# One attention group, one table load and one copy moved in the gate stage of an eight-core two-layer kernel

**Profile.** How to read it: one execution, slowest core, us unless ns; L and a number is a source line. 1 busy time by engine, 2 the same in 40 slices (tenths; PEclk the granted TensorE clock), 3 DMA queues, 4 the chain that set the end, 5 groups by cost and what they waited for, 6 DMA issues and landing times.

```text
span 3783.5 us, 80064 instructions; the slowest of 8 cores (3767.8 to 3783.5 us)
## 1 busy us (share of the span) xinstructions
PE 3528.6 (93%) x26144; PEld 1737.6 (46%) x26492; DVE 2256.5 (60%) x3625; ACT 2307.7 (61%) x5481; POOL 912.5 (24%) x900
## 2 busy tenths in 40 slices
PE   5998878799999999999999999999999999998898
PEld 3444434345444544445444554445444454443443
DVE  5887555266753866457753767537753667538752
ACT  4984467454785658755776558855787547854130
POOL 2124021340203401242103401043113402034112
PEclk8569989999999999999999999999999999999999
DMA  9769789953436343363335443363334533362445
GB/s 273 257 203 146 187 150 170 205 190 108 139 108 206 134 135 118 134 207 112 135 118 196 145 139 125 103 232 108 135 120 164 186 112 135 112 208 94 145 150 200
DMA packets 98558, 590.37 MB, mean 156 GB/s; under 512 B 11120, under 2 KB 11120, under 8 KB 47984
## 3 DMA queue, kind: packets, MB, share of 16 engines
q1 hardware_dynamic: 79056, 495.02, 39.3%
q0 software_dynamic: 19104, 90.20, 11.5%
HBM read 597.76 MB, written 58.72 MB: 174 GB/s over the span
## 4 chain that ended last, share of the span: by engine, by line
PE 72%; DVE 10%; DMA 7%; issue 5%; ACT 3%; POOL 1%; DVEq 0%; ACTq 0%; SPq 0%; POOLq 0%
PE ps L656 11%; PE ps L673 10%; PE ps L542 10%; PE ps L506 10%; PE ps L308 6%; PE ps L325 6%; PE ps L577 5%; DMA ring<-wb 4%; PE ps L365 3%; PE ps L561 2%; PE ps L519 2%; PE ps L643 2%; PE ps L291 2%; ACT E L735 2%; PE ps L625 2%
## 5 line engine op out<-in xcount | busy, mean ns | idle before, releaser
L735 ACT ACTIVATE E<-ps,mcols 128x512 bf16<-128x512 f32 x2048 | 1378.0, 685 | 460.6 <-PE ps L325 446.3
L542 PE MATMUL ps<-ring,H 128*128 128x512 fp8e4 x2048 | 471.6, 383 | 33.2 <-DVE xA L1199 16.9
L673 PE MATMUL ps<-ring,H 128*128 128x512 bf16 x1973 | 456.9, 382 | 18.1 <-DMA ring<-wb 14.2
L656 PE MATMUL ps<-H,ring 128*128 128x512 bf16 x1966 | 455.8, 381 | 13.6 <-DMA ring<-wb 9.4
L506 PE MATMUL ps<-xqT,ring 128*128 128x512 bf16 x2007 | 443.3, 380 | 5.3 <-DVE qpk L982 2.0
L308 PE MATMUL ps<-qpk 64*128 64x512 bf16 x2048 | 408.9, 407 | 14.1 <-ACT E L735 10.3
L735 ACT ACTIVATION_READ_ACCUMULATOR E<-ps,mcols 128x1 f32 x2048 | 415.2, 203 | 0.0
L325 PEld LDWEIGHTS ps<-V,E 128*128 128x128 bf16 x8192 | 291.9, 101 | 247.7 <-issue 246.1
L325 PE MATMUL ps<-V,E 128*128 128x64 bf16 x8192 | 363.8, 200 | 9.0 <-DVE raw L956 7.7
L1603 DVE TENSOR_TENSOR H<-tmp 128x512 bf16<-128x512 f32 x256 | 176.6, 690 | 297.3 <-ACT tmp L925 297.2
L1678 POOL TENSOR_TENSOR tmp<-tmp 128x512 f32<-128x512 f32 x248 | 316.1, 1275 | 111.2 <-ACT tmp L864 96.5
(11 more groups left out here) (206 smaller groups left out, 4521.0 us busy)
## 6 DMA issues: line engine op xcount, KB each, us to landing
ring<-wb SPq DMA_DIRECT2D x330, 1024.0 KB, 5.0
ring<-w SPq DMA_DIRECT2D x192, 512.0 KB, 3.3
wb<-wc POOLq DMA_DIRECT2D x30, 1024.0 KB, 31.3
H<-wl SPq DMA_DIRECT2D x12, 2048.0 KB, 13.9
out<-xA POOLq DMA_DIRECT2D x32, 512.0 KB, 4.0
xA<-x POOLq DMA_DIRECT2D x28, 512.0 KB, 5.6
x<-wl SPq DMA_DIRECT2D x5, 2048.0 KB, 13.6
xA<-wl SPq DMA_DIRECT2D x5, 2048.0 KB, 12.5
```

The lines of the kernel that those rows point to most:

```text
L542: ins = e.matmul(pss[i][:], hqT[p][:, fb * 256 + i * 128:fb * 256 + i * 128 + 128], ring8[w % RING][:, (fb % 8) * 512:(fb % 8) * 512 + 512 ...
L656: ins = e.matmul(ps[:], ring[w % RING][:, (fb % 4) * 1024 + k * 128: (fb % 4) * 1024 + k * 128 + 128], ymT[:, k * 512:(k + 1) * 512], star ...
L673: ins = e.matmul(pss[i][:], kkT[:, fb * 512 + t * 128:fb * 512 + t * 128 + 128], ring[w % RING][:, (fb % 8) * 512:(fb % 8) * 512 + 512], s ...
L735: e.activation(out=E[:, es + 512 * a:es + 512 * a + 512], in_=Sps[2 * (s % 2) + a][:], func=AF.Exp, scale=1.0 / 32.0, bias=mcols[:, 2 * pr ...
```

**Timings so far.**

| what | before |
|---|---|
| time, median of 3 runs | 3782.01 us (3780.33 to 3782.53) |
| time of the profiled execution | 3785.03 us |
| its span, slowest core | 3783.5 us (all cores 3767.8 to 3783.5) |
| mean granted TensorE clock, by core | 0.959 to 0.962 |
| TensorE busy | 3528.6 us, 93% |
| ScalarE busy | 2307.7 us, 61% |
| VectorE busy | 2256.5 us, 60% |
| chain that ended last | 72% TensorE, 10% VectorE, 7% DMA, 5% issue, 3% ScalarE |
| table loads at the gate's tangent (line 918) | 8, of 1.28 us each |

**Computes.**

```python
# x: (16, 2048, 1024) f32
# layer 0
xn = layernorm(x)
q  = (xn @ wq.T + bq).reshape(16 heads, ...)           # q = k = v
a  = softmax(q @ q.T / 32) @ q                         # per head, 64 wide
x  = x + (a @ wu.T + bu) + bitlinear(gelu(bitlinear(xn, w1)), w2)
# layer 1
xn = layernorm(x); xp = shift(xn)
k, v, r = mix(xn, xp) @ Wk, @ Wv, sigmoid(@ Wr)
x1 = xn + (r * wkv(k, v)) @ Wo                          # output product
yn = layernorm(x1); yp = shift(yn)
kk = square(relu((0.5 * yn + 0.5 * yp) @ Wfk))
rr = sigmoid(yn @ Wfr)                                  # gate
x  = x + x1 + rr * (kk @ Wfv) + (dequantised xn @ (ternary - 1) + bias)
```

**Modification.** Three things. (1) Unit 73, the second unit of the gate, is no longer followed by an attention step; every later step comes one entry later in `steps`, and the last, which followed unit 139, now follows unit 141. (2) At unit 66, in the output product, ScalarE computes one tangent of 128 x 1 into a new tile `tab`, which nothing reads. (3) After unit 71 VectorE first takes the attention step, with its copy of a quarter, and then the mix of the first half (`y_mix(c, 0)`), where it was the other way round.

```diff
--- before.py
+++ after.py
@@ -79,6 +79,7 @@
     e2 = sb("e2", [128, 2], BF16)
     cols = sb("cols", [128, NCOL], F32)
     ewc = sb("ewc", [128, 8], F32)
+    tab = sb("tab", [128, 8], F32)
     zc = sb("zc", [128, 256], F32)
     zs = sb("zs", [128, 64], F32)
     zi = sb("zi", [128, 64], F32)
@@ -178,7 +179,7 @@
     steps = []
     for u in range(144):
         lo = steps[-1].stop if steps else 0
-        now = (0 if u < 8 else u % 2 or lo >= 65) + more.get(u, 0)
+        now = (0 if u < 8 or u == 73 else u % 2 or lo >= 65) + more.get(u, 0)
         steps.append(range(lo, min(NGRP, lo + now)))
 
     DIRECT = range(10, 14)
@@ -906,6 +907,8 @@
                         after(c, 40)
                     after(c, 36 + q)
             for u in range(60, 72):
+                if u == 66:
+                    e.activation(out=tab[:, c:c + 1], in_=cols[:, 0:1], func=AF.Tanh)
                 after(c, u)
             for un in range(8):
                 p, hf, i = un // 4, (un // 2) % 2, un % 2
@@ -1426,10 +1429,12 @@
             if u in (70, 74):
                 for k in range(2):
                     y_evac(c, (u - 70) // 4, k)
-            if u in (71, 74):
-                y_mix(c, (u - 70) // 4)
+            if u == 74:
+                y_mix(c, 1)
             for s in sched(c, u):
                 step(c + 1, s)
+            if u == 71:
+                y_mix(c, 0)
 
         def prep(k):
```

**Predicted.** TensorE, busy 93% of the span, was taken as the bound. Waits and clock of 2.0 + 1.1 + 1.2, against about 1.3, plus the late 1.1, made 4.1 us a chunk, 29 us over seven: 3753 us, range 3744 to 3770.

**After the run.** The edit saved 0.69% of the run time.

| what | before | after |
|---|---|---|
| time, median of 5 runs | 3782.53 us | 3758.53 us |
| ratio of the times | | 0.9931, 95% interval 0.9915 to 0.9947 |
| profiled execution, slowest core's span | 3783.5 us | 3756.9 us |
| spans of the cores | 3767.8 to 3783.5 us | 3732.5 to 3756.9 us |
| TensorE busy | 93% | 94% |

The kernel became 24.0 us faster, 0.7%.

A forecast was written before the change was run, and what follows sets the result against it.

The forecast's parts named there:

- the clock term: Gate, behind the 2.0 us wait: matmuls slowed by a granted clock of 0.65 over 4.5 us, counted as 1.2 us a chunk.
- The gate's three waits: Gate, each chunk: TensorE's waits of 2.0 us (tangent) and 1.1 us (copy) go; one of about 1.3 us for normalisation comes.
- The late wait: Late output stage: the transposes' 1.1 us wait for VectorE's normalised quarter goes, as its copy leaves the same unit's evacuation.
- The group costs its own time elsewhere: End of the chunk: the moved attention group costs its 1.15 us of TensorE there, so the sum holds only waits.
- the end of the copy's wait: Gate: the 1.1 us wait for the quarter's copy goes because its reader comes a pair of units later.
- The way to the other side: Later units: copies behind VectorE work, two 2 us waits a chunk with 1.2 us clock dips, 45 us lost, 3798 us; slower 0.03.

**Why the prediction was right, and where its sizes were off.**

**The outcome and its main cause.** The kernel became faster, 3782.5 to 3758.5 us, because TensorE waited less for ScalarE's queue in the gate and no longer for VectorE's at the end of the output stage. In each of the seven chunks that carry attention for the next one, the gate's part is worth 2.6 us, of which 1.7 are idle time and 0.5 are clock that was lost behind it, and the output stage's part 1.2 us. Forecast were 29 us, measured 24; the direction, the range and the mechanism of the waits held, and the size of the clock term did not.

**The gate's three waits: right.** The prediction said that TensorE's waits of 2.0 us for the gate's third tangent, which stood on ScalarE behind a table load, a normalisation and four exponentials, and of 1.1 us for a copy on VectorE would go, and that a new wait of about 1.3 us for the normalisation would take their place. After the change the first two are zero (they were 14.0 and 8.1 us in all, mean of the cores) and the third is 13.7 us where it was 3.3 (1.53 us in a gate). That is (14.0 + 8.1 - 10.4) / 7 = 1.7 us a chunk, forecast 1.8.

**The group and the table load each had a part.** The prediction named the two without weighing them. With only the attention group taken out of the gate, the kernel measured 0.9978 of before; with only the load and the copy moved, 0.9979; with all, 0.9931. With the group still there the wait of 2.0 us for the tangent stayed exactly as it was. With the load still there TensorE waited 2.32 us for the normalisation, and in 38 of 48 gates (six chunks on eight cores) lost 1.7 us of clock behind it (22.16 against 20.49 us). In gates whose clock held, the two parts simply add up, 2.86 and 0.79 us against 3.62 for all; what comes on top when both are made is that the clock no longer falls.

**The clock term: mis-sized.** The prediction took 1.2 us of slower matmuls for every chunk, from one gate whose granted clock averaged 0.65 over 4.5 us. But of 48 gates before, 29 held the clock at 1.00 and took 23.2 to 23.4 us, and only 19 took 24.5 to 24.7, at a mean granted clock of 0.93: the clock fell in 40% of them, for 1.3 us. That is 19 / 48 x 1.3 = 0.5 us a chunk, 3.6 us in all and not 8.4. The cost of one fall was read rightly; that every chunk pays it was not. These 4.8 us are about the distance between the 29 us forecast and the 24 measured. The Trainium skill, in "TensorE: Matmul & The Clock Gate", Part 1, says of a kernel's start that the number of slow matmuls differs from run to run because the monitor behind the gate runs free. Here, in the middle of a kernel, the same two waits were followed by a fall in 19 gates and by none in 29; whether that is the cause, no run here shows.

**The late wait: right, and a little more.** The prediction estimated that a wait of 1.1 us at the end of the output stage would go, because VectorE's copy of the last quarter would no longer stand behind the emptying of the output tiles in the same unit. With only that slide made, by leaving an attention group out in the output stage, behind unit 117, and not in the gate, the output stage fell from 71.20 to 69.98 us and the kernel took 0.9976 of its time. About a third of the gain is here, 1.2 us a chunk: 1.06 of wait and 0.16 besides.

**The group costs its own time elsewhere: right.** The prediction left the group's work out of its sum, as it only moves to the end of the chunk. The output stage is 71.09 us with it and 69.98 without, at the same place of the last copy: 1.11 us, forecast 1.15.

**The copy ahead of the mix: credited with nothing by name, worth nothing.** The prediction put the end of the copy's wait down to its reader, which comes two units later. So it was: in the changed kernel with the mix put first again, the gate took the same 19.73 us and no wait for the copy came back. Alone in the kernel before, the copy ahead even cost 0.91 us a chunk in the gate.

**The way to the other side did not come.** The prediction's strongest rival was that copies of quarters would slide behind VectorE's quantising passes and make two new waits of 2 us a chunk. In chunk 3 a copy does stand behind two such passes of 1.53 us together, but in chunks 1 to 6 of the 8 cores TensorE never waits for a copy. The hidden layer took 75.25 us against 74.83, and the 0.42 us is a transposition of 8 matmuls that slid there out of the gate.

**The sum.** In the gate 23.86 - 19.73 = 4.13, less the group's 1.11 and the transposition's 0.42, is 2.6 us; with the late 1.2 us it is 3.8 a chunk and 26.7 us for seven. Idle time (3.28 us before, 1.56 after) and clock account for 2.2 of the 2.6; the other 0.4 us lie in TensorE's busy time: in gates whose clock held, it was 1.85 us less, where the group and the transposition cost 1.53 in the stages that took them. Why they took more in the gate stays open. So the forecast of 4.1 us a chunk came nearer than its terms did: 0.7 too much for the clock was made up in part by these 0.4, which no term named. The time measured is that of the slowest core, and 24.0 and 26.7 us cannot be told apart by its interval.

**What to carry to other kernels.**

A wait of the bottleneck engine says which queue held it, and the cure is to be read from everything that stands in that queue ahead of the awaited result: here the load and the group each held TensorE up, and moving the copy alone only exchanged one wait for another. Where optional work is woven in, leave it out at the unit where another engine is full and let it slide; but look at every later place where it then meets other work (here a gain of 1.2 us a chunk), and do not put two such groups closer together than ScalarE can serve them. A clock loss read behind one wait is to be counted over all of them before it goes into a sum.

**What was not expected of the hardware.**

- The same length of wait can be free or dear. With 1.53 us in one piece the clock fell in none of 48 gates, with 2.3 us in one piece in 38, with 1.1 and 2.0 us at a distance of 3.4 us in 19 (in each of the two kernels that have them so), with 1.2 and 2.0 us at 1.05 us in 41, and with 0.4 and 2.0 us at 1.05 us in 7. A fall cost 1.2 to 1.7 us, near the size of the wait, and 2.4 us in the 15 gates where it lasted longest. The counts are of one execution of each kernel.
- Moving the table load hid it wholly: 1.28 us in a pause of ScalarE of 1.8 us, with 0.27 us left. From the end of the last read before it (1896.97) to the start of the tangent behind it (1898.28) there are 1.31 us. The Trainium skill, in "ScalarE: Activation LUTs", section "What ACT_TABLE_LOAD costs", gives 1283 ns for the load and some 1380 ns more for a drain, about 2.66 us for a switch. The load's duration of 1.28 us agrees; the 1.31 us from end to start leave no room for the drain, and the measurement decides.
- The exponentials behind the early tangent ran without a further load: the load on line 911 serves the exponentials, tangents and rectifiers that follow. There are 8 such loads in the whole span, as many as stood at the gate before, so the load was moved and not doubled.
